# Attention and expert layer: the other TensorE work moves to the odd steps of the score loop

## The edit

Two tables of the projections, the table after attention and the experts' start get other step numbers, so that all entries of TensorE but the fills stand at odd steps. The experts of a row begin at step 7 instead of 3. SyncE's loop is lengthened by `LAG` = 5 steps, since the last store of row 2 now falls behind step 215. No operation is added or left out.

```diff
-PREP = dict(ln1=3, ln1_var=9, ln1_out=11, ln1_out2=12, xT=18, q=22, k=24, stack=32, v=36)
-PREP_ROW1 = dict(ln1=9, ln1_var=10, ln1_out=15, ln1_out2=17, xT=21, q=26, k=28, stack=31, v=37)
-
-POST = dict(oT0=9, oT1=11, onT=12, y=14, ln2=14, ln2_var=15, ln2_out=18, ln2_out2=18, x2T=21, logits=24, index=24, top=24, gates=24, gates2=26)
-
-MOE = (3, 2)
+PREP = dict(ln1=3, ln1_var=9, ln1_out=11, ln1_out2=12, xT=23, q=27, k=29, stack=37, v=39)
+PREP_ROW1 = dict(ln1=9, ln1_var=10, ln1_out=15, ln1_out2=17, xT=21, q=27, k=29, stack=32, v=37)
+
+POST = dict(oT0=9, oT1=11, onT=13, y=15, ln2=15, ln2_var=16, ln2_out=19, ln2_out2=19, x2T=23, logits=27, index=27, top=27, gates=27, gates2=29)
+
+MOE = (7, 2)
...
-            for now in range(NF * (NU + 1)):
+            for now in range(NF * (NU + 1) + LAG):
                 for b in due("stack", now):
```

## The computation

```python
# x (4, 512, 128); 16 heads of width 8; 8 experts of 128x128, the best 2 per token
def attn(x):
    c_q = x @ W_dq                                   # 128 -> 32
    Q = (c_q @ W_uq).reshape(B, S, 16, 8)
    c_kv = x @ W_dkv
    K = (c_kv @ W_uk).reshape(B, S, 16, 8)
    V = (c_kv @ W_uv).reshape(B, S, 16, 8)
    scores = jnp.einsum('bqhd,bkhd->bhqk', Q, K) / math.sqrt(8)
    scores = jnp.where(causal, scores, -jnp.inf)
    out = jnp.einsum('bhqk,bkhd->bqhd', softmax(scores), V).reshape(B, S, 128)
    return out @ W_o

def ffn(x):
    gates = softmax(x @ Wg + bg)
    topk_gates, topk_idx = top_k(gates, 2)
    topk_gates = topk_gates / sum(topk_gates)
    expert_out = jnp.einsum('nd,edo->neo', x, We) + be
    return sum(expert_out[topk_idx] * topk_gates)

x = x + attn(layernorm(x))
x = x + ffn(layernorm(x))
```

## Where the time went without the edit

| | |
|---|---|
| Time, median of 3 | 252.28 us (250.53 to 255.45) |
| Profiled execution: time, span | 254.37 us, 252.5 us |
| TensorE busy | 204.3 us (81%), 2737 matmuls |
| VectorE busy | 169.9 us (67%) |
| ScalarE busy | 126.0 us (50%), 180 exponentials of 494 ns |
| GpSimd busy | 67.9 us (27%) |
| 98 to 123 us: TensorE, VectorE, ScalarE busy | 23.04, 21.99, 15.62 of 25 us, granted clock 1.00 |
| 24 to 48 us: TensorE busy | 19.76 of 24 us, granted clock 0.53 |
| 200 to 226 us: TensorE, VectorE, ScalarE busy | 24.22, 7.53, 18.55 of 26 us, granted clock 1.00 |

### Its profile

The page is one execution under the profiler, slowest core; times in us unless marked ns, Lnnn a source line. Parts: engine busy times, 40 slices in busy tenths (PEclk is TensorE's granted clock), DMA queues, the critical chain, the costliest instruction groups (busy, mean ns, idle before and its releaser), DMA issues.

```text
span 252.5 us, 6926 instructions
## 1 busy us (share of the span) xinstructions
PE 204.3 (81%) x2737; PEld 92.7 (37%) x2737; DVE 169.9 (67%) x476; ACT 126.0 (50%) x317; POOL 67.9 (27%) x100
## 2 busy tenths in 40 slices
PE   3933878898698888999988889999878899986940
PEld 1411242244223345533333455433334453344410
DVE  5185985747966796897857968957765951214796
ACT  3230001647556557456574675476654548682150
POOL 7063100300010201007742100067400104761155
PEclk9995555779869999999999999999979999999996
DMA  4059930450000270000002610000000000000001
GB/s 114 24 153 242 224 104 13 103 142 3 3 3 3 57 197 3 5 3 14 12 13 57 165 45 5 6 10 13 25 1 3 3 5 3 21 23 0 0 10 31
DMA packets 16655, 11.74 MB, mean 46 GB/s; under 512 B 3664, under 2 KB 16432, under 8 KB 16624
## 3 DMA queue, kind: packets, MB, share of 16 engines
q1 hardware_dynamic: 16048, 10.49, 16.5%
q0 software_dynamic: 288, 0.79, 1.2%
q10 hardware_dynamic: 288, 0.03, 0.1%
HBM read 1.73 MB, written 1.05 MB: 11 GB/s over the span
## 4 chain that ended last, share of the span: by engine, by line
PE 48%; DVE 25%; ACT 9%; issue 7%; POOL 4%; DMA 4%; SPq 2%; DVEq 0%; ACTq 0%; POOLq 0%
PE PV L575 9%; DVE MX L924 9%; PE SA L552 5%; PE SA L558 5%; ACT PR L769 4%; PE MA L493 4%; DVE TOK L903 3%; PE MB L649 3%; PE MA L649 3%; PE SM L525 2%; DMA QS<-PT 2%; DVE ST L885 2%; DVE RES L912 2%; PE SM L472 2%; PE MB L592 2%
## 5 line engine op out<-in xcount | busy, mean ns | idle before, releaser
L924 DVE TENSOR_REDUCE MX<-SM 128x1 f32<-128x512 f32 (+5 forms) x192 | 97.4, 550 | 28.9 <-PE SM L525 27.7
L769 ACT ACTIVATE PR<-SA 128x512 f32<-128x512 f32 (+4 forms) x180 | 81.8, 494 | 50.2 <-PE SA L558 47.6
L525 PE MATMUL SM<-KS,QS 64*64 64x64 bf16 (+7 forms) x512 | 63.3, 318 | 0.0
L558 PE MATMUL SA<-QS,KS 64*64 64x384 bf16 (+7 forms) x480 | 56.3, 298 | 0.0
L519 PE MATMUL SM<-MSK,identb 64*64 64x64 bf16 (+1 forms) x384 | 42.7, 229 | 12.2 <-DMA QS<-PT 7.1
L552 PE MATMUL SA<-MSK,identb 64*64 64x64 bf16 (+1 forms) x360 | 39.5, 220 | 9.8 <-ACT PR L769 5.7
L575 PE MATMUL PV<-PR,VB 128*32 128x64 f32 (+7 forms) x512 | 46.5, 436 | 0.7 <-ACT PR L769 0.4
L552 PEld LDWEIGHTS SA<-MSK,identb 64*64 64x64 bf16 x360 | 18.8, 107 | 60.5 <-ACT PR L769 35.1
L413 POOL TENSOR_TENSOR PROD<-PROD 128x512 f32<-128x512 f32 x13 | 16.5, 1266 | 52.7 <-ACT PROD L806 51.5
L396 POOL TENSOR_TENSOR RS<-VE,mhalf 128x4 f32<-128x4 f32 (+1 forms) x9 | 8.5, 949 | 78.4 <-DVE VE L893 78.3
L519 PEld LDWEIGHTS SM<-MSK,identb 64*64 64x64 bf16 x384 | 20.0, 109 | 23.6 <-DVE MX L924 14.6
(11 more groups left out here) (149 smaller groups left out, 250.6 us busy)
## 6 DMA issues: line engine op xcount, KB each, us to landing
QS<-PT SPq DMA_DIRECT2D x24, 128.0 KB, 2.5
KS<-PT SPq DMA_DIRECT2D x18, 128.0 KB, 2.4
X<-in_L_attn_x_dram SPq DMA_DIRECT2D x4, 256.0 KB, 4.9
QS<-ZR SPq DMA_DIRECT2D x8, 128.0 KB, 3.2
KS<-ON SPq DMA_DIRECT2D x8, 128.0 KB, 3.3
out_dram<-TOK SPq DMA_DIRECT2D x16, 64.0 KB, 1.5
KS<-PT POOLq DMA_DIRECT2D x6, 128.0 KB, 4.2
WE<-in_L_ffn_We_dram SPq DMA_DIRECT2D x1, 512.0 KB, 5.7
```

What stands on the lines that cost most here:

```text
L525: last = pe.matmul(bank[SUB * s:SUB * s + SUB, SUB * c * j:SUB * c * (j + 1)], QS[k, b, h, SUB * i:SUB * c], KS[k, b, h, 0:SUB * c], start ...
L558: last = pe.matmul(bank[SUB * s:SUB * s + SUB, SUB * c * j:SUB * c * (j + 1)], KS[k, b, h, SUB * i:SUB * i + SUB], QS[k, b, h, SUB * i:S], ...
L769: act.activation(PR[:, (I * u + i) % NPR, q:q + m, 0:SUB * c], att_bank(u, n)[:, 0:m * SUB * c].rearrange("p (j w) -> p j w", j=m), ACT.Ex ...
L924: dve.tensor_reduce(MX[:, u % 2, q:q + m, c - 1], SM[F % NSM][:, 0:m * SUB * c].rearrange("p (j w) -> p j w", j=m), AX.X, ALU.max).then_in ...
```

## Timing with the edit

The kernel now needs 1.8% more time.

The change made the kernel slower: 257.31 us median (256.55 to 259.45) against 252.95 us for the kernel before beside it, ratio 1.0181 with a 95% interval of 1.0135 to 1.0226. Ratios here are worked out from the single runs, without the few slow ones, and so are not quite the quotients of the medians. The range given was 245.8 to 254.0 us.

What follows compares the result with a forecast made beforehand. TensorE was taken to set the pace. Joined visits (1.4 us) and shorter waits (0.75 and 1.0 us) sum to 3.2 us gained, less 0.7 us for ScalarE, giving 249.8 us, 8 in 10 between 245.8 and 254.0.

Steps and rivals of the forecast that it cites:

- its clock is full: Between 98 and 123 us TensorE sets the pace, busy 23.0 of 25 us, with its clock at full rate.
- Joined visits: Projections put behind a value group in the same step: 14 visits of TensorE saved at 0.1 us each, 1.4 us.
- Shorter waits: TensorE's waits for the normalised heads and the second norm shrink as later steps give VectorE time: 0.75 and 1.0 us.
- ScalarE running dry: Loss of 0.7 us set against the gain: longer TensorE bursts outlast the two score banks, which cover 1 us.
- The strongest way to slower: x2T's copy goes ahead of the shift rows on ScalarE; 2.2 us wait at three group ends, about 257 us; slower 0.09.

## Afterwards

### Why the prediction was wrong

It forecast 249.8 us for 252.3, a small gain, and gave slower by over 2% a chance of 0.09; the kernel took 257.3 us, 1.8% more (1.35 to 2.26%).

**The main cause is TensorE's clock.** The experts moved from step 3 to step 7, and the router came to stand behind a value group at step 3. Two expert pairs thus left the first steps of groups 4, 6 and 8. There TensorE is now busy 92, 85 and 80% of the time, where it was 95 to 98%, and its granted clock falls to half as the experts begin or up to 2 us ahead of them: for 6.9, 3.4 and 3.4 us. From the start of group 4 to the end the kernel before took 147.6 us, the changed one 151.8 us.

With 11 useless matmuls of 0.21 us put ahead of those falls, two of the three vanished in its profile, the third was halved, and the same stretch took 147.5 us. That kernel came to 1.0025 times the kernel before (0.9981 to 1.007), though it had 2.3 us of work more; the change alone is at 1.0181 (1.0135 to 1.0226).

With everything moved but the turned normalised heads, the output projection and the second norm, the kernel took 258.98 us, with the three falls at the same steps; with the projections alone moved it took 253.6 us and had none of them. These two kernels differ in the turned second norm (x2T), the router, the gates and the experts alone. From the second to the first TensorE's busy time in groups 4, 6 and 8 grew from 66.1 to 73.4 us, while its time not busy fell from 5.2 to 4.2 us: matmuls that took longer, not waits.

Whether x2T, the router or the experts weighs most among them was not separated: in the order of this kernel the experts can't start at step 3 alone, since their weighing on VectorE needs the gates, which VectorE then makes two steps later. Nor was it separated what in the thinned steps lets the clock fall, the short waits or the narrower matmuls left there. The busy share alone doesn't tell: groups 3 and 5 of the kernel before were busy 19.78 of 22.10 us (90%) at full clock.

**The step that failed: "its clock is full".** The prediction read a granted clock of 1.00 in the stretch from 98 to 123 us and kept it for the kernel to come, so that moved matmuls kept their price and a wait only cost its own length. So its sum had no term for the clock. The runs showed one: 13.7 us at half clock in groups 4, 6 and 8 that had been at full clock. The same 2737 matmuls took 6.6 us more in all (204.3 to 210.9 us busy), more than the 5.1 us by which the profiled span grew; 3.8 us of it lies in these three groups (69.3 to 73.2 us). The profile before gave a hint, half clock from 67.2 to 74.0 and from 186.6 to 190.0 us: full clock in one stretch was no promise for another schedule.

The Trainium skill, "TensorE: Matmul & The Clock Gate", section "A second HAM failure mode: psum-queue depth-cycling", tells of a kernel in which TensorE idled briefly between groups of matmuls, and so often that its clock swung between the two levels. The trace agrees in that no long wait stood ahead of a fall: at 111.6 us TensorE had been busy 5.34 of 5.80 us since the group began. Whether such short waits are the reason here no run shows by itself.

**Joined visits, 1.4 us: right as far as a pair shows it.** A value group and a projection took 2.36 us in two steps and 2.26 us in one, the 0.1 us that was estimated per visit.

**Shorter waits, 1.75 us: right in kind, a little large.** The wait for the second norm went from 1.0 us to none, that for the heads from 1.9 to 1.5 us: 1.4 us. All time of TensorE that is not busy fell by 1.5 us.

**ScalarE running dry, 0.7 us: right in kind, a little large, and not the cause.** TensorE's wait for the exponentials went from 3.4 to 3.8 us between 73 and 226 us. VectorE did not run it dry either: the wait for the maxima went from 4.4 to 4.3 us.

**The strongest way to slower named another mechanism.** It had the wait for the shift rows appear at three group ends. In that stretch the wait is 2.2 us before and 2.2 us after, in three pieces instead of one. Slower came true, but by the clock; that the 257 us named for this way lies next to the 257.3 us measured is luck.

What stays open: with one fall left and useless matmuls in it, the repaired kernel doesn't tell whether the change without any fall would be faster than the kernel before. Each kernel has one profile, so how often a fall comes at a given place is not known.

### What to carry to other kernels

Where the granted clock of a profile has dips, a schedule that thins TensorE's work in one place can be priced twice: by the wait, and by the half clock of what follows; so move dense work away from a sparse stretch only after a look at the clock line around it. When a move makes a kernel slower, compare busy time and waits apart: more busy time from the same matmuls points to the clock, and the granted clock of the stretch decides. Useless matmuls put into waits that exist anyway are a cheap test of it.

### What the runs showed of the hardware

The clock fell behind stretches in which no single wait was long: at most 0.46 us ahead of the fall at 111.6 us, 0.86 us ahead of that at 166.3 us and 0.82 us ahead of that at 210.6 us, with TensorE busy 92, 85 and 80% of the time since the group began. With four matmuls of zeros more in the same steps of group 6 the clock stayed full, where without them 3.4 us at half clock followed.

Falls also differ from one kernel's profile to another's where the kernels are the same. Up to group 4 the change alone, with 24 and with 11 useless matmuls are one program; their first half-clock stretch ended at 57.0, 52.2 and 54.2 us, and only the last had a fall in group 3, from 91.8 to 95.2 us.
